# Relative cross-attention: the second distance transpose and the sum over masked weights change their places in the turn

### Which function is being tuned?

```python
q = query @ Wq + bq ; k = key @ Wk + bk ; v = value @ Wv + bv      # key = value = the context
attn1 = jnp.einsum('bhqd,bhkd->bhqk', rq, rk)
rel_k = rel_k_table[_rel_idx(t, s)]                                # clip(k - q, -32, 32) + 32
attn2 = jnp.einsum('bhqd,qkd->bhqk', rq, rel_k)
attn = jax.nn.softmax((attn1 + attn2) / scale, axis=-1)
w1 = jnp.einsum('bhqk,bhkd->bhqd', attn, rv)
rel_v = rel_v_table[_rel_idx(t, s)]
w2 = jnp.einsum('bhqk,qkd->bhqd', attn, rel_v)
x = (w1 + w2).transpose(0, 2, 1, 3).reshape(b, t, D_MODEL)
return x @ Wo + bo
```

### Which lines change?

Job 11 (d1) moves from place 12 to place 13, job 12 (w2) from 13 to 14, and job 13 (out) from 14 to 15. So TensorE fills d1 between the first and second step of the transposes of the last group, no longer behind its scores, and w2 and out each one step later. On VectorE the sum over `far` moves ahead of the jobs of places 8 and 9: it now comes before the take of v1 (job 8), where it came after. No work is added or left out.

```diff
-        PLACES = [[0], [1], [2], [3], [4], [5], [6], [7], [], [8], [9], [10], [11], [12], [13], []]
+        PLACES = [[0], [1], [2], [3], [4], [5], [6], [7], [], [8], [9], [10], [], [11], [12], [13]]
...
                     maxima(t, g, 1)
+                    if g == 2 and prev.within(B):
+                        dve.wait_ge(s_far, prev.i + 1)
+                        dve.wait_ge(s_pdist, 16 * prev.i + 16)
+                        nc.vector.reduce_sum(by_dist[:, :, 0], far[:], AX.X).then_inc(s_far_sum, 1)
                     for k in range(4):
                         if g == GROUPS - 1 and k == 2:
                             normalise(t + 3)
                         empty(t, 4 * g + k)
-                        if g == 2 and k == 1 and prev.within(B):
-                            dve.wait_ge(s_far, prev.i + 1)
-                            dve.wait_ge(s_pdist, 16 * prev.i + 16)
-                            nc.vector.reduce_sum(by_dist[:, :, 0], far[:], AX.X).then_inc(s_far_sum, 1)
```

### Where does the old version spend its time?

One profiled execution on the slowest core, in us unless ns is written; L12 is line 12 of the kernel. 1 busy time (PEld: TensorE's weight loads), 2 busy tenths in 40 slices (PEclk: granted clock), 3 DMA queues, 4 the chain that ended last, 5 costly groups with the idle time before them and its releaser, 6 DMA issues. The chain is left out here.

```text
span 2664.2 us, 52615 instructions
## 1 busy us (share of the span) xinstructions
PE 2327.1 (87%) x18240; PEld 1863.2 (70%) x18240; DVE 1498.8 (56%) x2902; ACT 1255.0 (47%) x2722; POOL 632.0 (24%) x690
## 2 busy tenths in 40 slices
PE   8989999957999999939997999999999998794057
PEld 5769999856999999828884667666666666452045
DVE  5866666656111113238884666666666664545865
ACT  2223333310433344328873666666666664436743
POOL 1101111136344444444451121111111120000000
PEclk9999999967999999969998999999999998797579
DMA  2132222172899999730014555555555552010111
GB/s 83 41 87 68 67 67 67 45 246 102 293 344 341 344 345 344 241 132 1 0 26 106 129 127 136 125 131 127 125 136 126 130 125 54 38 56 0 58 44 41
DMA packets 375990, 339.40 MB, mean 127 GB/s; under 512 B 70226, under 2 KB 351852, under 8 KB 374636
## 3 DMA queue, kind: packets, MB, share of 16 engines
q1 hardware_dynamic: 311148, 294.82, 37.3%
q10 hardware_dynamic: 52480, 26.83, 3.9%
q0 software_dynamic: 12288, 16.79, 2.9%
HBM read 255.03 MB, written 83.37 MB: 127 GB/s over the span
## 5 line engine op out<-in xcount | busy, mean ns | idle before, releaser
L2269 ACT COPY rel_probT<-rel_ps_t 121x400 f32<-121x400 f32 x384 | 193.6, 504 | 173.3 <-PE rel_ps_t L2482 173.3
L2281 ACT ACTIVATE rel_prob<-rel_ps_s,rel_nmx 100x361 f32<-100x361 f32 x512 | 263.7, 576 | 2.6 <-DVE rel_nmx L2357 2.4
L2482 PE MATMUL rel_ps_t<-rel_ident,rel_prob 100*121 100x100 f32 x1536 | 239.2, 278 | 6.7 <-ACT rel_probT L2269 6.7
L1378 PEld LDWEIGHTS moe_ps_h<-moe_xeT,moe_w 128*128 128x128 f32 x2048 | 241.5, 194 | 5.1 <-issue 1.9
L2482 PEld LDWEIGHTS rel_ps_t<-rel_ident,rel_prob 100*121 100x121 f32 x1536 | 202.5, 186 | 58.1 <-ACT rel_probT L2269 20.5
L1378 PE MATMUL moe_ps_h<-moe_xeT,moe_w 128*128 128x128 f32 x2048 | 242.0, 277 | 1.3 <-DVE moe_xeT L1543 1.3
L2357 DVE TENSOR_REDUCE rel_nmx<-rel_ps_s 100x2 f32<-100x722 f32 x256 | 232.8, 909 | 8.8
L1378 PE MATMUL moe_ps_y<-moe_w,moe_hT 128*128 128x256 f32 x1024 | 231.5, 379 | 0.0
L2996 PE MATMUL ffd_ps_y<-ffn_w_dT,ffd_oq 128*100 128x256 f32 x384 | 86.2, 386 | 139.8 <-DVE ffd_oq L2941 134.2
L1369 ACT ACTIVATE moe_hT<-moe_ps_h,moe_b 128x128 f32<-128x128 f32 x512 | 142.9, 376 | 138.5 <-PE moe_ps_h L1378 138.2
L1378 PEld LDWEIGHTS moe_ps_y<-moe_w,moe_hT 128*128 128x128 f32 x1024 | 189.6, 190 | 23.2
(11 more groups left out here) (431 smaller groups left out, 4965.8 us busy)
## 6 DMA issues: line engine op xcount, KB each, us to landing
moe_w<-in_L_ffn_w SPq DMA_DIRECT2D x128, 1024.0 KB, 9.5
rel_scores<-rel_r_ext SPq DMA_DIRECT2D x32, 818.8 KB
rel_r_key<-rel_scores SPq DMA_DIRECT2D x32, 818.8 KB
rel_weights<-rel_prob ACTq DMA_DIRECT2D x128, 204.7 KB
rel_by_dist<-rel_weights SPq DMA_DIRECT2D x32, 400.0 KB
mut_ctx_nat<-in_ctx SPq DMA_DIRECT2D x32, 363.0 KB
mut_ctx_T<-in_ctxT SPq DMA_DIRECT2D x16, 722.0 KB
rel_ctx_T<-in_ctxT SPq DMA_DIRECT2D x32, 361.0 KB, 9.6
```

Of the source, the lines that this page charges most:

```text
L1378: return nc.tensor.matmul(out, lhsT, rhs, start=(k == 0), stop=(k == n - 1))
L2269: nc.scalar.copy(probT[:, pg % 2, c], ps_pT).then_inc(s_t_sb, 1)
L2281: last = nc.scalar.activation(prob[:, t.parity, slot, :], ps_s[0:S, j, 0:L], ACT.Exp, bias=nmx[:, slot:slot + 1])
L2482: last = nc.tensor.transpose(ps_pT[:, j, :], prob[:, pt.parity, QUAD * pg + j, c * STEP:c * STEP + R], ident[0:S, 0:S])
```

### What were the times without the change?

| | before |
|---|---|
| median of 3 runs | 2665.95 us (2662.74 to 2668.4) |
| the profiled execution, its own time | 2665.95 us |
| its span in the profile | 2664.2 us, 52615 instructions |
| TensorE matmul busy | 2327.1 us (87%) |
| VectorE busy | 1498.8 us (56%) |
| ScalarE busy | 1255.0 us (47%) |
| GpSimd busy | 632.0 us (24%) |
| mean granted TensorE clock | 0.932 |

### Faster or slower?

New time over old: 1.0061, so slower.

| | before | after |
|---|---|---|
| median | 2666.43 us (6 runs, 2662.74 to 2668.4) | 2680.45 us (6 runs, 2676.55 to 2684.97) |
| ratio, 95% interval | 1 | 1.0061 [1.0048, 1.0074] |
| span of the profiled execution | 2664.2 us | 2677.1 us |

What follows compares the result with a forecast made beforehand. The prediction took TensorE to bound the stage. Its terms summed to 0.4 us by 32 elements = 13 us, less some hidden at the turn's ends, giving 2677 us, range 2661 to 2688, with chance 0.68 of slower.

Steps and rivals of the forecast that it cites:

- less some: At the turn's ends: some of the summed 13 us loss would be hidden; no separate size given, forecast 2677 us.
- TensorE bounds the stage, so only its gaps count: Middle of the stage: TensorE busy 291.24 of 300 us, so a change counts only by gaps opened or closed there.
- The wait ahead of d0 stays: Before d0's transposes: the 0.56 us gap stays, as d0 now waits for v1's take instead of the sum; 0 us.
- The wait for the transposes' tile: Between the last group's first and second transposes: ps_t must be emptied, copy ending at 1.26 against 0.99; about 0.3 us.
- w2 waits for d1's copy: Last group: d1's copy, behind two exponentials, ends near 2.57, w2's first products near 2.51; up to 0.1 us more.
- out keeps its short wait: Output projection in its later place: its short wait stays as before, with nothing added to the sum.
- The strongest argument for the other side: Before d0: the 0.56 us gap closes and the new gap hides; 18 us less, 2648 us; chance of faster 0.12.

### Why was the prediction right, and which term was too small?

The forecast was 13 us more "less some", a kernel at 2677 us, 11 us slower; it measured 2680.45 us, 14 us slower by the medians, at a ratio of 1.0061 [1.0048, 1.0074], which is 16 us. The names: a turn handles one batch element; d0 and d1 are the two halves of the transposes of the weights laid out by distance, w2 the products that read the copies of both, and out the output projection behind them. TensorE fills each, and another engine empties its bank.

The main cause is that d1 was put between the first and second transposes of the turn's last group. They share one PSUM tile, which ScalarE must copy out in between. That round takes 1.32 us from start to start. In the kernel before, w2's products of 2.05 us stood there and filled it; d1's 0.49 us do not, and TensorE waits: 0.33 us of the 0.58 us that a turn became longer. With d1 back behind the scores and nothing put in that place, the 1.32 us stayed the same and the kernel took 2696.34 us, 1.0098 of before. Most of the rest, 0.21 us, is that w2 then stood waiting for the copy of d1.

- **TensorE bounds the stage, so only its gaps count.** Right. Its granted clock is 1.00 between 1900 and 2200 us before and after, and the length of a turn accounts for the time: about 28 of the turns are alike, and 28 x 0.58 = 16 us for the change, as its ratio has it. With the place between the transposes empty a turn took 0.88 us more than before, 28 x 0.88 = 25 us, against a ratio of 1.0098 = 26 us. With ScalarE's copy of d1 moved ahead of the two exponentials the turns fit less well: 28 x 0.40 = 11 us, against a ratio of 1.0029 [1.0018, 1.0039], which is 5 to 10 us.
- **The wait ahead of d0 stays: 0 us.** Right in mechanism, and nearly in size. d0 needs both the sum over the masked weights and the bank that v1's take (VectorE's copy of a value projection) empties, and VectorE does them back to back, so swapping them only changed the releaser. The idle time went from 0.56 to 0.46 us. With the sum moved alone a turn was 0.06 us shorter, and the kernel measured 0.9989 [0.9974, 1.0003] of before.
- **The wait for the transposes' tile: about 0.3 us a turn.** Right: 0.31 us idle, 0.33 from start to start. The Trainium skill, Perfetto Trace Analysis, Matmuls, says that independent matmul groups should rotate through different PSUM banks, so that one group's evacuation overlaps the next group's matmuls. The trace agrees from the other side: this one tile does not rotate, and in its round of 1.32 us TensorE had 0.50 us of transposes and 0.49 us of d1 to do.
- **w2 waits for d1's copy: up to 0.1 us.** Too small; this is the term that was mis-sized. It measured 0.21 us (0.10 before w2's second products and 0.11 within them). The copy's end, 2.56 us after the first transposes, came where the forecast had it (2.57). But the forecast set it only against the end of w2's first products, and left out that the wait also holds back the weight load of the second products. In the kernel before, that load started 0.17 us ahead of its matmuls; in the kernel after, both start together, and the matmuls take 0.11 us longer to the next start. With ScalarE's copy of d1 moved ahead of the two exponentials both parts were gone (0.71 and 1.35 us to the next starts, as before), a turn was 0.19 us shorter, and the kernel measured 1.0029 [1.0018, 1.0039] of before in place of 1.0061.
- **out keeps its short wait.** Right for the wait (0.15 us where the traces list it, before and after). But out takes 1.03 us to the next start where the next turn's scores follow it directly, and 0.94 where transposes follow. That 0.09 us was put at nothing. All four kernels with out in its later place show 1.03 or 1.04 us, also those in which w2 isn't held up, and both kernels with out in its old place show 0.94 or 0.95. Why the step is longer ahead of the scores isn't shown.
- **Less some hidden at the turn's ends.** Nearly nothing: outside the last group a turn is about 0.04 us shorter, and the move of the sum alone accounts for that. What does make the total less than 32 times the loss of one turn is that only about 28 turns are full ones.

Per turn, the forecast had 0.3 + 0.1 = 0.4 us; the trace has 0.33 + 0.21 + 0.09 = 0.63 in the last group, and 0.58 for the whole turn. The missing 0.2 us times 28 turns is 5 us, which is the distance from the forecast's 11 us to the 16 us of the ratio. Part of the closeness is luck: the discount from 13 to 11 us was for something hidden that the traces don't show, and it happens to be what 28 in place of 32 turns give (28 x 0.4 = 11 us); and the median of the six runs lies 3.5 us above the forecast, nearer than the ratio.

The strongest argument for the other side was that the gap ahead of d0 would close and make the kernel 18 us faster. It failed on the bank: the sum ended sooner, but d0's bank came free just when the sum had ended before, and 0.46 of the 0.56 us stayed.

### What carries over to other kernels?

Where one engine must empty a single tile between two of another's steps, measure the round from start to start (here 1.32 us) and keep at least that much other work between the steps (0.50 us of the step itself plus 0.82 us more); a job of 0.49 us moved there, in place of one of 2.05 us, leaves the rest open. Swapping two operations that one engine runs back to back moves the wait little when the waiting engine needs both of them (here by 0.10 us). Look at what the emptying engine does ahead of the copy that someone waits for: here a copy placed ahead of two exponentials gave back a third of what a turn had lost (0.19 of 0.58 us).

### What did the runs show of the hardware?

- A wait that holds back a weight load and its matmuls hardly shows as idle time of the matmuls. In the kernel after, the wait for d1's copy shows as an entry of matmuls longer by 0.10 us (1.62 against 1.52) and as 0.24 us of idle on the weight load's own row, which names the true releaser. The load was held back although what it loads, the table of values, had long been there: in this kernel the wait stands ahead of both.
- The granted clock in the stage's last turns differs between the profiled executions, and with it the span, by as much as the effects studied here. Busy time by stretch between the last two of VectorE's copies of the summed values, one a turn, first of the kernel after, then of the one with d1's copy moved ahead:

```profile
2244.37:2264.91 20.54, 16.57 (x187) 12.10 (x185) 10.82 (x18) 11.70 (x26) 2.30 (x1) 0.99 0.23 53
```

```profile
2240.23:2267.39 27.16, 23.42 (x188) 18.24 (x188) 10.87 (x17) 12.18 (x26) 2.31 (x1) 0.69 0.17 41
```

The same stretch took 20.54 us at a clock of 0.99, nearly all of it at the upper level of 2.4 GHz, and 27.16 us at 0.69, a mix of that and the lower level of 1.2 GHz. In the 10 us ahead of it TensorE's matmuls were busy 8.64 us in both. The profiled span of the second kernel (2679.2 us) lies above that of the first (2677.1 us), though its turns are shorter and its median is lower. Each of these is a single execution, so they don't show whether the edit has a part in it. Executions of one kernel differ too: in 25 of the kernel after, the mean clock over the span ran from 0.927 to 0.934, and the span from 2673.6 to 2687.1 us. So a small effect is read from the steady turns and from several runs, and not from one span.
